# Attention steps packed from twelve to ten a unit, maxima products regrouped, and the last chunk ended by halves

## The edit

The tiles of 384 and of 128 queries of each chunk are packed side by side into one step of 512 columns (PLACE_OF says which of the three buffers of probabilities a step uses, USED_BEFORE how many steps before that one was used). A unit has 10 steps, two of them with two masks. AHEAD goes from 3 to 2. The 38 maxima products go into steps 0 to 7 of the loop, and none into the last two. In the last unit, slots move, and the products of the first block of the feed-forward part are split into two calls. The last block of the last chunk works in two halves of 256 tokens, as does the last store. Empty lines, semaphore names and the argument `blocks=NH` of the ScalarE and VectorE feed_forward are left out; RINGS_SCORES loses its third pair (39, 39).

```diff
@@ -64,12 +64,30 @@
 ZEROS_BEFORE, ZEROS_AFTER = 20, 8
-STEPS = [(c, j, max(0, j * P - c * CH)) for c in range(2) for j in range(KT) if j * P < (c + 1) * CH]
+def packed_steps():
+    steps = []
+    for c in range(2):
+        j0 = c * TPC
+        steps += [(c, ((j, 0, 0),)) for j in range(j0 + 1)]
+        steps += [(c, ((j0 + 1, P, 0), (j0 + 3, 3 * P, 3 * P))), (c, ((j0 + 2, 2 * P, 0),))]
+    return steps
+STEPS = packed_steps()
+WIDTHS = [sum(CH - q0 for j, q0, at in tiles) for c, tiles in STEPS]
...
-AHEAD = 3
-DIAG = [s for s, (c, j, q0) in enumerate(STEPS) if j * P >= c * CH]
+AHEAD = 2
+MASKS = [(s, at) for s, (c, tiles) in enumerate(STEPS) for j, q0, at in tiles if j * P >= c * CH]
+DIAG = sorted({s for s, at in MASKS})
+PLACE_OF = (0, 1, 2, 0, 1, 2, 0, 1, 2, 1)
+USED_BEFORE = (3, 2, 2, 3, 3, 3, 3, 3, 3, 2)
@@ -100,9 +118,8 @@
         eng.nop(nofuse=True)
-RED_PLACES = ((3, 0, 1), (1, 2, 1), (1, 2, 0), (2, 1, 2), (2, 1, 2), (0, 3, 1),
-              (0, 2, 1), (0, 2, 1), (0, 2, 0), (2, 2, 0), (1, 0, 0), (0, 0, 0))
-OTHERS = {(2, 2): [("ot", 0, 0, 0)], (4, 2): [("mt", 0, 0, 0)], (10, 1): [("ot", 1, 0, 0)], (11, 1): [("mt", 1, 0, 0)]}
+RED_PLACES = ((1, 2, 2), (2, 2, 2), (2, 1, 1), (2, 1, 2), (2, 1, 2), (2, 1, 2), (2, 1, 2), (1, 2, 0), (0, 0, 0), (0, 0, 0))
+OTHERS = {(2, 2): [("ot", 0, 0, 0)], (4, 2): [("mt", 0, 0, 0)], (9, 1): [("mt", 1, 0, 0)], (9, 2): [("ot", 1, 0, 0)]}
@@ -298,7 +317,7 @@
             return t[:, bass.ds(c * TPC, TPC), :]
-        AT_SLOT, WO_SLOT, OUT_SLOT = 0, 2, 6
+        AT_SLOT, WO_SLOT, OUT_SLOT, UP_SLOT = 0, 2, 4, 6
@@ -449,11 +468,15 @@
             body(UNITS - 2, 0, False)
-            for c in range(NC):
+            out_t = out_d.rearrange("(t p) n -> p t n", p=P)
+            for c in range(NC - 1):
                 sp.wait_ge(res_added, RES["FF2"] + c + 1)
-                sp.dma_start(chunk_of(out_d.rearrange("(t p) n -> p t n", p=P), c), chunk_of(x, c)
-                             ).then_inc(out_sent, 16)
-            sp.wait_ge(out_sent, 16 * NC)
+                sp.dma_start(chunk_of(out_t, c), chunk_of(x, c)).then_inc(out_sent, 16)
+            for half in range(2):
+                tiles = slice((NC - 1) * TPC + 2 * half, (NC - 1) * TPC + 2 * half + 2)
+                sp.wait_ge(last_added, half + 1)
+                sp.dma_start(out_t[:, tiles, :], x[:, tiles, :]).then_inc(out_sent, 16)
+            sp.wait_ge(out_sent, 16 * (NC + 1))
@@ -497,9 +520,10 @@
                 last.then_inc(wo_done, 1)
-            def up(k, c, hc):
-                for ps, w, freed, done in ((ps_gate, w1, silu_done, gate_done), (ps_lin, w3, u_done, lin_done)):
+            def up(k, c, hc, sides_of=(0, 1)):
+                both = ((ps_gate, w1, silu_done, gate_done), (ps_lin, w3, u_done, lin_done))
+                for ps, w, freed, done in [both[side] for side in sides_of]:
@@ -543,6 +567,19 @@
+
+            def final_down():
+                hc = NH - 1
+                for half in range(2):
+                    pe.wait_ge(last_ul, half + 1)
+                    for t in (2 * half, 2 * half + 1):
+                        for n, (wp, up_) in enumerate(PASSES):
+                            lhs = (uh, ul)[up_]
+                            last = nc.tensor.matmul(ps_down[:, half, (t % 2) * D:(t % 2 + 1) * D],
+                                                    lhs[:, hc % 2, t * P:(t + 1) * P], w2[:, wp, hc, :],
+                                                    start=False, stop=n == 2, skip_group_check=True)
+                    last.then_inc(last_down_done, 1)
@@ -710,32 +747,35 @@
             def scores(step, s, p, par, unit):
-                c, j, q0 = STEPS[s]
+                c, tiles = STEPS[s]
...
-                    last = nc.tensor.matmul(ps_s[p][:, hh, 0:CH - q0], ks[:, par, j // TPC, h, (j % TPC) * P:(j % TPC + 1) * P],
-                                            qs[:, par, c, h, q0:CH], start=True, stop=True)
+                    for j, q0, at in tiles:
+                        last = nc.tensor.matmul(ps_s[p][:, hh, at:at + CH - q0],
+                                                ks[:, par, j // TPC, h, (j % TPC) * P:(j % TPC + 1) * P],
+                                                qs[:, par, c, h, q0:CH], start=at == 0, stop=True, skip_group_check=True)
...
-                c, j, q0 = STEPS[s]
+                c, tiles = STEPS[s]
                 pe.wait_ge(p_done, step * 2 + 2)
                 if s in DIAG:
-                    pe.wait_ge(p_masked, unit * len(DIAG) + (DIAG.index(s) + 1))
+                    pe.wait_ge(p_masked, unit * len(MASKS) + sum(1 for m, at in MASKS if m <= s))
...
-                for h in range(GH):
-                    last = nc.tensor.matmul(ps_o[VW * h:VW * (h + 1), q0:CH], vg[:, par, j, h, :],
-                                            probs[:, s % RING, h, 0:CH - q0], start=j == 0,
-                                            stop=j * P == (c + 1) * CH - P, tile_position=(0, VW * h),
-                                            skip_group_check=True)
+                for j, q0, at in tiles:
+                    for h in range(GH):
+                        last = nc.tensor.matmul(ps_o[VW * h:VW * (h + 1), q0:CH], vg[:, par, j, h, :],
+                                                probs[:, PLACE_OF[s], h, at:at + CH - q0], start=j == 0,
+                                                stop=s in (STEPS_C0 - 1, NSTEP - 1), tile_position=(0, VW * h),
+                                                skip_group_check=True)
@@ -818,6 +858,11 @@
                         else:
+                            if last and t == UP_SLOT:
+                                pe.wait_ge(xt_lo, fill_no("OUT", 0) + 1)
+                                pe.wait_ge(xt_hi, fill_no("OUT", 0) + 1)
+                                pe.wait_ge(ring_free, ring0 + pos)
+                                up(NC * NH, 0, 0, (0,))
@@ -830,11 +875,10 @@
                 if last:
-                    pe.wait_ge(xt_lo, fill_no("OUT", 0) + 1)
-                    pe.wait_ge(xt_hi, fill_no("OUT", 0) + 1)
-                    pe.wait_ge(ring_free, ring0 + pos)
-                    up(NC * NH, 0, 0)
+                    up(NC * NH, 0, 0, (1,))
                     values(UNITS * NSTEP - 1, NSTEP - 1, par, unit)
+                    pe.wait_ge(p_done, 2 * NSTEP * UNITS)
+                    att_transposes(1)
@@ -850,7 +894,7 @@
                 def extra(hc):
-                    if hc == 0:
+                    if hc == 0 and not (isinstance(c, int) and c == 1):
@@ -862,7 +906,7 @@
             feed_forward(1, fill_no("OUT", NC - 1) + 1, NC - 1, lambda: last_down(1, NC - 2), lambda hc: None)
-            last_down(1, NC - 1)
+            final_down()
@@ -1028,11 +1072,11 @@
             def exponentials(step, s, p):
-                c, j, q0 = STEPS[s]
+                n = WIDTHS[s]
                 act.wait_ge(s_ps, step * 2 + p + 1)
-                if p == 0 and (not isinstance(step, int) or step >= RING):
-                    act.wait_ge(pv_done, step - (RING - 1))
-                nc.scalar.activation(probs[:, s % RING, 2 * p:2 * p + 2, 0:CH - q0], ps_s[p][:, :, 0:CH - q0],
+                if p == 0 and (not isinstance(step, int) or step >= USED_BEFORE[s]):
+                    act.wait_ge(pv_done, step - USED_BEFORE[s] + 1)
+                nc.scalar.activation(probs[:, PLACE_OF[s], 2 * p:2 * p + 2, 0:n], ps_s[p][:, :, 0:n],
@@ -1081,7 +1125,13 @@
                 feed_forward(1, c, following(c + 1))
-            feed_forward(1, NC - 1, lambda hc: None)
+            feed_forward(1, NC - 1, lambda hc: None, NH - 1)
+            gate(2 * NC * NH - 1, NH - 1)
+            downs_before(act, 1, NC - 1, NH - 1)
+            for half in range(2):
+                cols = slice(half * CH // 2, (half + 1) * CH // 2)
+                act.wait_ge(last_u, half + 1)
+                nc.scalar.copy(uh[:, (NH - 1) % 2, cols], u[:, (NH - 1) % 2, cols]).then_inc(last_uh, 1)
@@ -1438,8 +1488,22 @@
                 feed_forward(1, c, following(c - 1, c + 1))
-            feed_forward(1, NC - 1, following(NC - 2, None))
-            add_residual("FF2", NC - 1)
+            feed_forward(1, NC - 1, following(NC - 2, None), NH - 1)
+            halves = [slice(half * CH // 2, (half + 1) * CH // 2) for half in range(2)]
+            b = (NH - 1) % 2
+            dve.wait_ge(silu_done, 2 * NC * NH)
+            dve.wait_ge(lin_done, 2 * NC * NH)
+            for cols in halves:
+                nc.vector.tensor_tensor(u[:, b, cols], u[:, b, cols], ps_lin[b][:, cols], ALU.mult).then_inc(last_u, 1)
+            for half, cols in enumerate(halves):
+                dve.wait_ge(last_uh, half + 1)
+                nc.vector.tensor_tensor(ul[:, b, cols], u[:, b, cols], uh[:, b, cols].bitcast(F32), ALU.subtract
+                                        ).then_inc(last_ul, 1)
+            for half in range(2):
+                dve.wait_ge(last_down_done, half + 1)
```

(18 more changed lines are left out.)

## What the kernel has to compute

```python
def ffn(x, W1, W2, W3):                       # hidden 1024
    hidden = silu(x @ W1.T) * (x @ W3.T)
    return fwht(hidden) @ W2.T                # Walsh-Hadamard over the 1024

def attn(x, Wqkv, bqkv, Wo, bo):
    kqv = (x @ Wqkv + bqkv).reshape(b, s, 3, 16, 16)
    q, k, v = kqv[:, :, 0], kqv[:, :, 1], kqv[:, :, 2]
    scores = einsum('bsnh,btnh->bnst', k, q) / 4
    scores = triu(scores) + -10000.0 * tril(ones, k=-1)
    p = softmax(scores, axis=2)               # over s, the keys
    out = einsum('bnkq,bknh->bqnh', p, v)
    return out.reshape(b, s, 256) @ Wo + bo

x = x + 0.5 * ffn(layernorm(x)); x = x + attn(layernorm(x)); x = x + 0.5 * ffn(layernorm(x))
```

## The kernel as it stood

| what | value |
|---|---|
| time, median of 3 runs (lowest, highest) | 616.9 us (615.53, 616.95) |
| the profiled execution: its time, its span | 616.94 us, 615.2 us |
| TensorE (PE) busy | 593.1 us, 96% |
| VectorE (DVE) busy | 408.9 us, 66% |
| ScalarE (ACT) busy | 287.8 us, 47% |
| GpSimd (POOL) busy | 144.2 us, 23% |
| mean granted TensorE clock | 0.996 |

### Its profile

The page is one execution under the profiler, slowest core; times in us unless marked ns, Lnnn a source line. Parts: engine busy times, 40 slices in busy tenths (PEclk is TensorE's granted clock), DMA queues, the critical chain, the costliest instruction groups (busy, mean ns, idle before and its releaser), DMA issues.

```text
span 615.2 us, 11638 instructions
## 1 busy us (share of the span) xinstructions
PE 593.1 (96%) x3890; PEld 402.1 (65%) x3890; DVE 408.9 (66%) x795; ACT 287.8 (47%) x440; POOL 144.2 (23%) x229
## 2 busy tenths in 40 slices
PE   8999999999989889999999999999999999999996
PEld 4778888888867534444343434444537889898885
DVE  6775665663679568888888888888643644546433
ACT  4433333323452656666666666565564332323231
POOL 1054100000355642414141424242420100100000
PEclk9999999999999989999999999999999999999999
DMA  8400000000277232212021202020000010010101
GB/s 292 157 2 1 1 0 0 1 1 1 57 209 196 54 94 62 79 29 79 26 78 26 78 26 78 26 53 1 3 0 1 2 33 2 2 34 0 35 0 35
DMA packets 26482, 28.53 MB, mean 46 GB/s; under 512 B 4176, under 2 KB 23632, under 8 KB 26448
## 3 DMA queue, kind: packets, MB, share of 16 engines
q1 hardware_dynamic: 26448, 28.08, 15.9%
HBM read 19.48 MB, written 8.39 MB: 45 GB/s over the span
## 4 chain that ended last, share of the span: by engine, by line
PE 84%; DVE 6%; ACT 3%; issue 2%; POOL 2%; DMA 1%; SPq 1%; DVEq 0%; POOLq 0%; ACTq 0%
PE bank L508 28%; PE pair L523 15%; PE bank L735 11%; PE pair L720 10%; PE bank L693 9%; ACT probs L1035 2%; PE bank L699 2%; PE pair L467 2%; DVE mp L1323 2%; PE pair L648 2%; PE pair L495 1%; PE bank L708 1%; POOL stage L1489 1%; PE bank L676 1%; PE bank L679 1%
## 5 line engine op out<-in xcount | busy, mean ns | idle before, releaser
L1323 DVE TENSOR_REDUCE mp<-bank 128x1 f32<-128x512 f32 (+3 forms) x304 | 183.9, 656 | 32.7 <-PE bank L699 20.2
L508 PE MATMUL bank<-xt,w 128*128 128x512 f32 (+1 forms) x768 | 187.9, 394 | 1.0 <-DVE w L1172 0.7
L1035 ACT ACTIVATE probs<-pair 128x1024 f32<-128x1024 f32 (+1 forms) x192 | 146.1, 811 | 75.3 <-PE pair L720 75.1
L508 PEld LDWEIGHTS bank<-xt,w 128*128 128x128 f32 x768 | 140.3, 189 | 29.3 <-DVE w L1172 1.1
L523 PE MATMUL pair<-w,uh 128*128 128x256 f32 x512 | 102.4, 284 | 1.6 <-DVE ul L1183 1.6
L693 PE MATMUL bank<-ks,qs 96*128 96x512 bf16 (+3 forms) x384 | 98.7, 328 | 0.8 <-DVE mp L1323 0.5
L899 ACT CAST uh<-u 128x512 fp32r<-128x512 f32 x64 | 39.7, 620 | 110.3 <-DVE u L1178 100.1
L1178 DVE TENSOR_TENSOR u<-u,bank 128x512 f32<-128x512 f32 x64 | 43.8, 684 | 70.0 <-PE bank L508 69.2
L720 PE MATMUL pair<-qs,ks 99*128 99x512 bf16 (+3 forms) x384 | 87.7, 329 | 2.2 <-ACT probs L1035 1.2
L523 PEld LDWEIGHTS pair<-w,uh 128*128 128x128 f32 x512 | 83.9, 191 | 4.5 <-DVE ul L1183 2.0
L735 PE MATMUL bank<-probs,vg 128*32 128x512 f32 (+3 forms) x768 | 83.0, 504 | 1.5 <-ACT probs L1035 1.4
(11 more groups left out here) (126 smaller groups left out, 503.5 us busy)
## 6 DMA issues: line engine op xcount, KB each, us to landing
parts<-stage SPq DMA_DIRECT2D x32, 192.0 KB, 2.8
qs<-parts SPq DMA_DIRECT2D x16, 192.0 KB, 2.9
qs<-parts SPq DMA_DIRECT2D x48, 64.0 KB, 2.6
ks<-parts SPq DMA_DIRECT2D x16, 192.0 KB, 3.0
ks<-parts SPq DMA_DIRECT2D x48, 64.0 KB, 2.6
x<-in_x SPq DMA_DIRECT2D x4, 512.0 KB, 9.2
out_tokens<-x SPq DMA_DIRECT2D x4, 512.0 KB, 3.0
w_raw<-in_w2t SPq DMA_DIRECT2D x1, 1024.0 KB, 7.8
```

Of the source, the lines that this page charges most:

```text
L508: last = nc.tensor.matmul(ps[hc % 2][:], w[:, wp, d, hc * P:(hc + 1) * P], xt[:, bass.ds(c, 1), xp, d, :].rearrange("p o t -> p (o t)"), s ...
L1035: nc.scalar.activation(probs[:, s % RING, 2 * p:2 * p + 2, 0:CH - q0], ps_s[p][:, :, 0:CH - q0], ACT.Exp, scale=SCALE).then_inc(p_done, 1)
L1323: nc.vector.reduce_max(mp[:, at:at + heads], src[:, 0:heads * n].rearrange("p (h n) -> p h n", n=n), AX.X).then_inc(ring_free, 1)
```

## A guess before measuring

The prediction took TensorE and VectorE together, not the exponentials, to bound the attention part. From 616.9 us it took 7 us over seven units and 1.4 us at the end, giving 608.5 us, range 602 to 616 us.

## Timing with the edit

The edit hardly moved the run time (+0.41%).

The changed kernel took 618.63 us (median of 6 executions, 617.75 to 619.0), the kernel before beside it 615.59 us (615.41 to 616.95). The ratio is 1.0041 with a 95% interval of 1.0028 to 1.0054: slower by 3 us, where 608.5 us was predicted. The profiled executions lie closer together, 617.75 us (span 616.0) against 616.94 us (span 615.2), since both traces contain a stretch of 3.4 us at the lower TensorE clock, which lowers their mean clock to 0.996 and 0.997; most executions of the kernel before have a higher mean clock. So positions are compared between the traces, and times between the medians.

A forecast was written before the change was run, and what follows sets the result against it.

The forecast's parts named there:

- about 1 us a unit can go, 7 us over seven units: Attention units: of VectorE's 4.1 us idle before maxima reductions, about 1 us a unit goes, 7 us in all.
- Two short round trips between TensorE and ScalarE: Narrow steps, removed with four exponential calls a unit; one took 1.65 us for 0.66 us of exponentials, 0.80 us waiting before.
- VectorE should then run without a break: Attention unit: in the eight steps with maxima VectorE runs without a break.
- The two steps without maxima: Each unit: bound by ScalarE, about 4.7 us; VectorE has some 2 us of other work, idles 2.8 us or more.
- The rival named in the prediction: Steps without maxima: TensorE waits 1.5 us more a unit, net loss 0.8 us, about 621 us; slower by over 0.3%: 0.09.
- The first unit: Attention start: no term of its own; covered by about 1 us a unit, 7 us over seven units.
- I count nothing: Last unit: fewer steps, but projection and transposes come earlier against the same VectorE chain; no gain counted.
- The end by halves: Kernel's end: product, subtraction and down product overlap, half of 0.70, 0.70 and 1.70 us less fixed costs: 1.4 us off.

The follow-up runs named there:

- filling products: Four more products of 512 columns, result unused, added to the changed kernel where TensorE waits 1.02 us for the first unit's maxima; 617.33 us median.

## Looking back

### Why the prediction was wrong

**The main cause.** TensorE bounds the attention part, and the change packed the 38 products of the next unit's maxima into eight of ten steps, up to six and mostly five to a step. VectorE could not empty the three banks of the ring at that rate, so TensorE waited 0.66 us a unit for a bank, which it had not done before; and in the two steps left without maxima it had nothing to put in while it waited 0.66 us for exponentials (0.54 us before). Placing the same maxima over nine steps, with two items of the last step swapped, took the kernel from 618.6 to 610.8 us; the swap alone gave 616.6 us, so the places are worth 5.8 us. In that trace the waits for exponentials are gone and 0.28 us of those for a bank. Cutting VectorE's reductions to half their columns took 6.8 us off the changed kernel, and 3.9 us off the kernel before; that removed the waits for a bank and left those for exponentials.

**The step that failed: "about 1 us a unit can go, 7 us over seven units".** It was read from idle times of engines that were not the limit. VectorE idled because TensorE was full. Of the 4.1 us a unit that it stood idle before reductions 1.1 us did go, but into other idle time: in the two steps without maxima it now waits 1.83 us before it copies the transposed maxima and 1.59 us before it takes the attention output. A unit took 30.43 us before and 30.59 us after. Between TensorE's starts in the unit before there were only 3.6 us beyond what the columns need, 2.3 us of them the cost of entering and leaving the twelve groups of products by the values. At most 1.3 us were waits, so 1 us would have needed nearly all of them to go. Instead they grew to 1.9 us.

**"Two short round trips between TensorE and ScalarE" are removed.** The wait of 0.80 us before a narrow step's exponentials was ScalarE's. TensorE worked without a break in those steps, on maxima products placed there (from 337.8 to 340.7 us of its trace one product follows the other). What two steps fewer did save is two of the twelve switches, 0.4 us a unit.

**"VectorE should then run without a break" in the eight steps.** This failed too. In a steady unit it still idled between its runs of reductions there, for instance (the timeline of VectorE in the changed kernel, with the idle time before each run in brackets):

```profile
329.15 3.08 DVE L1373 TENSOR_REDUCE mp<-bank 128x1 f32<-128x512 f32 x5 [0.30 <-PE bank L730]
332.44 1.29 DVE L1373 TENSOR_REDUCE mp<-bank 128x1 f32<-128x512 f32 x2 [0.20 <-PE bank L730]
...
336.19 2.81 DVE L1373 TENSOR_REDUCE mp<-bank 128x1 f32<-128x384 f32 x5 [0.77 <-PE bank L736]
```

Each such idle time follows a group of values products, 1.0 us of TensorE's time in which it fills no bank, while VectorE needs 0.62 us a reduction. A ring of three banks cannot bridge both directions, so the two engines waited for each other by turns.

**The two steps without maxima.** About 4.7 us with ScalarE as their limit was right: from 312.04 us to the exponentials of the step behind them, at 316.86 us, it was 4.8 us. What was missed is that TensorE has only about 4 us of work there and no maxima to fill the rest. The rival named in the prediction, that waits in these two steps turn the gain into a loss of 0.8 us a unit, is the right side and half of the mechanism; its price was too high (0.16 us net), and the other half, the full ring, was not seen.

**The first unit.** The prediction gave it the same gain as a steady one. It lost instead: by scoring two steps ahead instead of three, TensorE came too early to the transposition of the first unit's maxima and stood still for 1.02 us, where the kernel before still had a step's products to do. In traces without a slow stretch, the time left over between TensorE's starts there is 6.1 us instead of 4.8 us. That the smaller lead is the reason is read from the order of TensorE's work; no run moved it alone.

**"I count nothing" for the last unit.** It cost time. With fewer steps in front of them, the transposes of the first chunk's normalised rows come before VectorE has them (TensorE's timeline in the changed kernel; the kernel before had no such gap there):

```profile
449.80 1.07 PE L775 MATMUL bank<-probs,vg 128*32 128x512 f32 x8
453.01 1.09 PE L490 MATMUL bank<-ident,xn 128*128 128x128 f32 x8 [2.14 <-DVE xn L1159]
```

From the start of the output projection (441.67 before, 443.41 after) to the first cast of the second feed-forward part (465.82 and 468.99) the traces drift apart by 3.17 - 1.74 = 1.4 us. No run here moved that slot alone.

**The clock.** All six timed executions of the changed kernel had a mean granted clock of 0.997 or 0.998. Of the 31 executions of the kernel before that ran beside the experiments 28 had 0.998 or more and took 614.99 to 615.65 us; the others took 616.67 to 617.80 us. The four further kernels with the changed start and last unit (halved reductions, nine steps, the swap alone, filling products) had 0.998 or more in only 15 of 30 executions. At a mean clock of 0.999 or more the changed kernel with only filling products added took 617.1 to 617.4 us. So about 1.3 us of the 3 us are likely the clock, which falls more often now, and some 1.8 us the waits themselves less the gain at the end: at that clock the attention changes cost about 617.2 - 613.2 = 4.0 us, of which the first unit's 1.3 us, 0.2 us in each of six steady units and the 1.4 us of the last unit make 3.9 us. In two traces of kernels with the change such a stretch begins right behind a wait of TensorE that the kernel before does not have: in the changed kernel at 222.9 us behind 1.02 us for the first unit's maxima, and with filling products at 452.1 us behind 2.14 us in the last unit. But the profiled execution of the kernel before has one too, from 221.2 us, close behind a wait of 1.02 us for exponentials at 219.9 us. That the added waits are what makes the clock fall more often was argued and not shown. The Trainium skill, page "TensorE: Matmul & The Clock Gate", section "Part 1: The HAM clock gate", says that the clock follows how busy TensorE has been. These places agree, as the clock fell right behind idle time; but the traces of the nine steps and of the swap alone have the same waits of 1.02 and 2.14 us at a mean clock of 1.000 and without such a stretch.

**The end by halves.** The direction was right, the terms were not: 1.4 us predicted, 2.1 us measured when it was put alone on the kernel before. The prediction took half of the product, the subtraction and the down product off the path. Product and subtraction did fall, from 0.70 to 0.43 and 0.44 us, and so did the cast between them, from 0.63 to 0.41 us; the down product did not (1.70 us before, 1.71 us now). What it left out made up for that: only half of the addition is left behind the down product (0.69 instead of 1.28 us), and the last store moves half the bytes: from the end of the last addition to the span's end it took 615.2 - 611.9 = 3.3 us before, and 616.0 - 613.4 = 2.6 us now.

### What to carry to other kernels

Idle time counts only on the engine that is the limit: before a forecast turns a wait into a gain, follow that engine through the very steps that the change removes and see whether it stands still. Where one engine fills a small ring and another empties it, keep the load of each step below what both can do, and leave some filling work for every step, also for those at the edge; here the same 38 products cost 5.8 us more in eight steps than in nine, and in nine the packed kernel was 4.5 us faster than the kernel before (2.1 us of it the end by halves). A slot placed by step number has to be read again when the steps before it become fewer.

### What was not expected of the hardware

- Entering or leaving a group of matmuls in tiles of 32 columns cost TensorE 0.09 us each time (0.31 us instead of 0.22 us between starts behind a product of 512 columns). It was not the change from bf16 to fp32: an fp32 product of full width behind the same bf16 product started after 0.23 us, and a bf16 product in a tile of 48 columns after 0.31 us.
- Executions of one program differed in their mean granted clock, and with it in time: 610.1 us at 1.000 and 611.7 to 614.9 us at 0.993 to 0.997 for the changed kernel with halved reductions. The three traces with a mean clock of 0.996 or 0.997 each have one stretch of 3.4 us at 1.2 GHz (from 221.2, 222.9 and 452.1 us); the five with 0.999 or 1.000 have none between 8 and 605 us.
